# A mixture-of-experts block: the rows of each token's two lowest experts read back before the other six

### What does this kernel compute?

```python
logits = x @ gate_w.T                                  # 2048 tokens, 64 experts
topv, topi = jax.lax.top_k(logits, TOP_K)              # 8 experts a token
rw = jax.nn.softmax(topv.astype(jnp.float32), axis=-1)
W = zeros((N, E)).at[arange(N)[:, None], topi].set(rw)
gu = jnp.einsum('nh,eih->nei', x, gu_w)
gate, up = (gu[..., :I], gu[..., I:])                  # I = 128
inter_w = jax.nn.silu(gate) * up * W[:, :, None]
out = jnp.einsum('nei,ehi->nh', inter_w, dp_w)
out = out + sigmoid(x @ sh_gate1_w.T) * shared_expert(x)
x = x + gb * out
```

### Which lines change?

The picks of a token are now ordered by expert: the key is expert x 2,048 + rank, and the slot address is worked out of the eight chosen keys instead of all 64. Pick 7 is then the token's lowest expert and pick 6 its second lowest. The largest expert among all tokens' picks 7, and among all picks 6, is found. After the last weight load has been issued, SyncE waits until the tiles up to that expert are stored, and issues one read of 256 KB for each token tile and each of the two picks, into 32 buffers of their own. GpSimd adds the two rows of each token after its last gather. The read-back reads the other six rows, in halves of three, with five buffers instead of four; TensorE sums four of them, VectorE adds two, and GpSimd's sum.

```diff
-BACK = 4
-BY_PE = 6
+BACK = 5
+EARLY = 2
+LATE = TOPK - EARLY
+BY_PE = 4
...
-        back = [(front[:, i * TOPK * D:(i + 1) * TOPK * D] if i < 3 else wqkv[:, 0:TOPK * D])
-                .rearrange("p (k d) -> p k d", k=TOPK) for i in range(BACK)]
+        back = [(front[:, i * LATE * D:(i + 1) * LATE * D] if i < 3 else wqkv[:, (i - 3) * LATE * D:(i - 2) * LATE * D])
+                .rearrange("p (k d) -> p k d", k=LATE) for i in range(BACK)]
+        early = ([wo[:, i, :] for i in range(4)] + [xn[:, i, :] for i in range(4)] + [h2[:, i, :] for i in range(4)]
...
+        early = [early[k * TILES:(k + 1) * TILES] for k in range(EARLY)]
...
+            sp.wait_ge(s_far_e, 1)
+            for k in range(EARLY):
+                e = sp.value_load(far_e[k:k + 1, 0:1], min_val=1, max_val=EXPERTS)
+                tiles = sp.value_load(cum_i[0:1, bass.ds(e, 1)], min_val=1, max_val=EXPERT_TILES)
+                for landed in s_sc:
+                    sp.wait_ge(landed, ((tiles + (YBUFS - 1)) >> (YBUFS.bit_length() - 1)) * 16)
+                    apart(sp)
+                for g in range(TILES):
+                    sp.dma_start(early[k][g], y_view[g, :, TOPK - 1 - k, :]).then_inc(s_early[k], 16)
             sp.wait_ge(s_w, 16 * EXPERTS)
...
-                    ks = slice(h * TOPK // 2, (h + 1) * TOPK // 2)
+                    ks = slice(h * LATE // 2, (h + 1) * LATE // 2)
...
+            for k in range(EARLY):
+                pool.wait_ge(s_early[k], 16 * TILES)
+            for g in range(TILES):
+                pool.tensor_tensor(early[0][g], early[0][g], early[1][g], ALU.add).then_inc(s_esum, 1)
...
+            def spots(b, at, t):
+
+                step(t, ve.tensor_scalar(spot[:, at, :], ktop[:, b * TPB:(b + 1) * TPB, :][:, at, :], -1.0, None, ALU.add))
+                t.mark(ve.tensor_scalar(spot_p[:, at, :], spot[:, at, :], P - 1, 10, ALU.bitwise_and, ALU.logical_shift_left))
+                step(t, ve.tensor_scalar(spot_c[:, at, :], spot[:, at, :], 7, None, ALU.logical_shift_right))
+                ve.tensor_tensor(place[b % 2][:, at, :], spot_c[:, at, :], spot_p[:, at, :], ALU.bitwise_or).then_inc(s_place, 1)
...
-                t.mark(ve.tensor_scalar(flat(rank_p), flat(rank_i), P - 1, 10, ALU.bitwise_and, ALU.logical_shift_left))
-                step(t, ve.tensor_scalar(flat(rank_c), flat(rank_i), 7, None, ALU.logical_shift_right))
-                step(t, ve.tensor_tensor(flat(rank_c), flat(rank_c), flat(rank_p), ALU.bitwise_or))
-                step(t, ve.tensor_tensor(rank_c[:, :, :], rank_c[:, :, :],
-                                         first_col[:, :].unsqueeze(1).to_broadcast([P, TPB, EXPERTS]), ALU.bitwise_or))
+                step(t, ve.tensor_tensor(rank_c[:, :, :], rank_i[:, :, :],
+                                         first_row[:, :].unsqueeze(1).to_broadcast([P, TPB, EXPERTS]), ALU.bitwise_or))
...
+                    for k in range(EARLY):
+                        ve.max(far[:, k, :], ktop[:, :, TOPK - 1 - k]).then_inc(s_far, 1)
...
+            ve.wait_ge(s_farT, 1)
+            step(t0, ve.max(far_row[:, :], bank[6][0:EARLY, 256:256 + P]))
+            step(t0, ve.tensor_scalar(far_e[:, :], far_row[:, 0:1], float(TOKENS - 1), None, ALU.add))
+            ve.tensor_scalar(far_e[:, :], far_e[:, :], TOKENS.bit_length() - 1, None, ALU.logical_shift_right).then_inc(s_far_e, 1)
...
-                step(tf, ve.tensor_tensor(part[:, 6, :], part[:, 6, :], part[:, 7, :], ALU.add))
+                step(tf, ve.tensor_tensor(part[:, 4, :], part[:, 4, :], part[:, 5, :], ALU.add))
+                ve.wait_ge(s_esum, g + 1)
+                step(tf, ve.tensor_tensor(part[:, 4, :], part[:, 4, :], early[0][g], ALU.add))
...
+            pe.wait_ge(s_far, EARLY)
+            pe.transpose(bank[6][0:EARLY, 256:256 + P], far[:, :, 0], ident).then_inc(s_farT, 1)
```

More of the change, by code:

```diff
@@ L134, in build @@
         pair = sb("pair", [P, TILES, TOPK], I32)
-        first_col = sb("first_col", [P, EXPERTS], I32)
+        first_row = sb("first_row", [P, EXPERTS], I32)
         bqc = sb("bqc", [P, KC])
@@ L167, in build @@
         rank_i = sb("rank_i", [P, TPB, EXPERTS], I32)
-        rank_p = sb("rank_p", [P, TPB, EXPERTS], I32)
         rank_c = sb("rank_c", [P, TPB, EXPERTS], I32)
         key = sb("key", [P, TPB, EXPERTS])
-        ktop = sb("ktop", [P, TPB, TOPK])
+        ktop = sb("ktop", [P, TILES, TOPK])
+        spot = sb("spot", [P, TPB, TOPK], I32)
+        spot_p = sb("spot_p", [P, TPB, TOPK], I32)
+        spot_c = sb("spot_c", [P, TPB, TOPK], I32)
+        far = sb("far", [P, EARLY, TOPK])
+        far_row = sb("far_row", [EARLY, TOPK])
+        far_e = sb("far_e", [EARLY, 1], I32)
         place = [sb(f"place{i}", [P, TPB, TOPK], I32) for i in range(2)]
@@ L192, in build @@
         yb = [region[4][:, i * D:(i + 1) * D] for i in range(YBUFS)]
-        back = [(front[:, i * TOPK * D:(i + 1) * TOPK * D] if i < 3 else wqkv[:, 0:TOPK * D])
-                .rearrange("p (k d) -> p k d", k=TOPK) for i in range(BACK)]
+        back = [(front[:, i * LATE * D:(i + 1) * LATE * D] if i < 3 else wqkv[:, (i - 3) * LATE * D:(i - 2) * LATE * D])
+                .rearrange("p (k d) -> p k d", k=LATE) for i in range(BACK)]
+        early = ([wo[:, i, :] for i in range(4)] + [xn[:, i, :] for i in range(4)] + [h2[:, i, :] for i in range(4)]
+                 + [rows_a[:, i, :] for i in range(3)] + [rows_b[:, i, :] for i in range(2)] + [bias_kv[:, i, :] for i in range(2)]
+                 + [r[:, 2 * i:2 * i + 2, :].rearrange("p a c -> p (a c)") for r in (kcos, ksin) for i in range(2)]
+                 + [qcos[:, :], qsin[:, :], shared_act[:, :], shared_inter[:, :]]
+                 + [shared_w[:, i * D:(i + 1) * D] for i in range(3)] + [region[5][:, i * D:(i + 1) * D] for i in (2, 3)])
+        early = [early[k * TILES:(k + 1) * TILES] for k in range(EARLY)]
+        assert all(len(e) == TILES for e in early)
         modr = [h2[0:BATCH, 0:3, :], h2T[0:BATCH, 0:3, :]]
@@ L313, in build @@
         s_fl = [[sem(f"s_fl{i}a"), sem(f"s_fl{i}b")] for i in range(BACK)]
+        s_far = sem("s_far")
+        s_farT = sem("s_farT")
+        s_far_e = sem("s_far_e")
+        s_early = [sem(f"s_early{k}") for k in range(EARLY)]
+        s_esum = sem("s_esum")
         s_ft = sem("s_ft")
@@ L478, in _ @@
             pool.iota(pair[:, :, :], pattern=[[P * TOPK, TILES], [1, TOPK]], base=0, channel_multiplier=TOPK).then_inc(s_fill, 1)
-            pool.iota(first_col[:, :], pattern=[[SLOT_COLS, EXPERTS]], base=0, channel_multiplier=0).then_inc(s_fill, 1)
+            pool.iota(first_row[:, :], pattern=[[TOKENS, EXPERTS]], base=0, channel_multiplier=0).then_inc(s_fill, 1)
             PRES = 2 * TPB
@@ L910, in places @@
                 for i in range(TPB):
-                    c = t.mark(ve.max(ktop[:, i, :], key[:, i, :]))
+                    c = t.mark(ve.max(ktop[:, b * TPB + i, :], key[:, i, :]))
+                ve.wait_ge(s_vd, c)
                 if b >= 2:
                     ve.wait_ge(s_scat[b % 2], 16 * TOPK * TPB * (b // 2))
-                ve.wait_ge(s_vd, c)
-                ve.tensor_scalar(place[b % 2][:, :, :], ktop[:, :, :], -1.0, None, ALU.add).then_inc(s_place, 1)
+                spots(b, slice(0, TPB), t)
                 assert t.n == VD, t.n
@@ L999, in places_half @@
                     ve.nop().then_inc(s_rd, 1)
[L1000 to L1004, removed]
+                step(t, ve.tensor_tensor(rank_c[:, at, :], rank_i[:, at, :],
+                                         first_row[:, :].unsqueeze(1).to_broadcast([P, HT, EXPERTS]), ALU.bitwise_or))
                 ve.scalar_tensor_tensor(out=key[:, at, :], in0=rank_c[:, at, :], scalar=1.0, in1=mask[:, at, 1:EV],
@@ L1008, in places_half @@
                 for i in range(TPB)[at]:
-                    c = t.mark(ve.max(ktop[:, i, :], key[:, i, :]))
+                    c = t.mark(ve.max(ktop[:, b * TPB + i, :], key[:, i, :]))
                 ve.wait_ge(s_vd, c)
-                ve.tensor_scalar(place[b % 2][:, at, :], ktop[:, at, :], -1.0, None, ALU.add).then_inc(s_place, 1)
+                spots(b, at, t)
             VC = 3 + 3 * TPB
@@ L1190, in _ @@
                 ve.wait_ge(s_fl[g % BACK][1], 16 * (g // BACK + 1))
-                step(tf, ve.tensor_tensor(part[:, 6, :], part[:, 6, :], part[:, 7, :], ALU.add))
+                step(tf, ve.tensor_tensor(part[:, 4, :], part[:, 4, :], part[:, 5, :], ALU.add))
+                ve.wait_ge(s_esum, g + 1)
+                step(tf, ve.tensor_tensor(part[:, 4, :], part[:, 4, :], early[0][g], ALU.add))
                 ve.wait_ge(s_ft, g + 1)
-                step(tf, ve.tensor_tensor(part[:, 6, :], part[:, 6, :], bank[g % BACK][:, :], ALU.add))
-                step(tf, ve.tensor_tensor(part[:, 6, :], part[:, 6, :], rows_g[:, g // TPB, :], ALU.mult))
-                ve.tensor_tensor(x_at(g), x_at(g), part[:, 6, :], ALU.add).then_inc(s_fo, 1)
```

(7 more changed lines are left out.)

### Where does the old version spend its time?

How to read it: one execution, slowest core, us unless ns; L and a number is a source line. 1 busy time by engine, 2 the same in 40 slices (tenths; PEclk the granted TensorE clock), 3 DMA queues, 4 the chain that set the end, 5 groups by cost and what they waited for, 6 DMA issues and landing times.

```text
span 1048.6 us, 18741 instructions
## 1 busy us (share of the span) xinstructions
PE 954.9 (91%) x3629; PEld 581.6 (55%) x3630; DVE 533.4 (51%) x1384; ACT 276.5 (26%) x792; POOL 559.8 (53%) x532
## 2 busy tenths in 40 slices
PE   5999989889989853899999999999999999995997
PEld 1434534444343521677777777777777777762433
DVE  2773685875865673244444444444444444432544
ACT  2012312213121210233333333333333333330000
POOL 0413544773875775566666666666666666661000
PEclk9999999989989967899999999999999999997999
DMA  8832020011001023477676777767677677526997
GB/s 328 312 94 95 1 66 31 0 41 55 1 6 60 0 76 111 141 238 235 218 247 226 236 273 248 268 223 247 226 249 261 235 229 245 193 88 279 421 423 318
DMA packets 62596, 189.94 MB, mean 181 GB/s; under 512 B 18742, under 2 KB 19382, under 8 KB 58344
## 3 DMA queue, kind: packets, MB, share of 16 engines
q1 hardware_dynamic: 32472, 118.18, 30.4%
q0 software_dynamic: 30096, 71.43, 21.7%
HBM read 157.34 MB, written 51.49 MB: 199 GB/s over the span
## 4 chain that ended last, share of the span: by engine, by line
PE 73%; DVE 7%; DMA 4%; POOL 3%; issue 3%; DVEq 0%; ACT 0%; SPq 0%; POOLq 0%
PE bank L1450 27%; PE bank L1458 14%; PE bank L1445 7%; PE bank L1510 5%; PE bank L1242 5%; PE bank L1287 5%; PE bank L1253 4%; POOL slot_table L508 3%; DMA wqkv<-y_rows 3%; PE bank L1347 2%; PE bank L1465 2%; PE bank L1311 1%; PE bank L1264 1%; DVE seen L1034 1%; DVE front L835 1%
## 5 line engine op out<-in xcount | busy, mean ns | idle before, releaser
L1450 PE MATMUL bank<-wqkv,h2T 128*128 x1280 | 305.3, 381 | 0.0
L1450 PEld LDWEIGHTS bank<-wqkv,h2T 128*128 128x128 f32 x1280 | 231.3, 191 | 26.1
L560 POOL DMA_INDIRECT y_rows<-front,sid x160 | 164.6, 1029 | 138.8 <-issue 91.7
L550 POOL DMA_INDIRECT front<-h_rows,gid x165 | 169.9, 1030 | 64.0 <-issue 49.8
L1458 PE MATMUL bank<-wqkv,front 128*128 x320 | 166.5, 602 | 8.1 <-issue 6.0
L508 POOL DMA_INDIRECT slot_table<-pair,place x128 | 129.6, 1012 | 62.1 <-issue 33.9
L716 ACT ACTIVATE h2T<-bank 128x512 f32<-128x512 f32 x161 | 96.1, 597 | 199.5 <-PE bank L1445 199.5
L1145 DVE SCALAR_TENSOR_TENSOR front<-bank,wgt,front 128x128 f32<-128x128 f32 x160 | 56.1, 351 | 164.0 <-ACT front L722 164.0
L1445 PEld LDWEIGHTS bank<-const,front 128*128 128x128 f32 x644 | 80.7, 142 | 104.0 <-issue 99.8
L1242 PE MATMUL bank<-wqkv,front 128*128 128x512 f32 x256 | 119.5, 618 | 20.1 <-DVEq L834 13.2
L1153 DVE COPY front<-bank 128x512 f32<-128x512 f32 x160 | 110.6, 691 | 46.8 <-PE bank L1458 33.1
(11 more groups left out here) (206 smaller groups left out, 907.8 us busy)
## 6 DMA issues: line engine op xcount, KB each, us to landing
wqkv<-in_experts SPq DMA_DIRECT2D x64, 768.0 KB
front<-y_rows SPq DMA_DIRECT2D x24, 1024.0 KB, 13.4
wqkv<-y_rows SPq DMA_DIRECT2D x8, 1024.0 KB, 15.5
front<-in_w_mod SPq DMA_DIRECT2D x6, 1024.0 KB, 11.2
x<-in_x SPq DMA_DIRECT2D x4, 1024.0 KB, 11.5
h_rows<-h SPq DMA_DIRECT2D x4, 1024.0 KB, 4.5
out_dram<-x SPq DMA_DIRECT2D x16, 256.0 KB, 15.0
rows_a<-mod_rows SPq DMA_DIRECT2D x12, 256.0 KB, 3.5
```

What stands on the lines that cost most here:

```text
L550: pool.indirect_dma_start(out=xg[s], out_offset=None, in_=h2_rows[:, :], in_offset=bass.IndirectOffsetOnAxis(ap=gid[:, s:s + 1], axis=0), ...
L560: pool.indirect_dma_start(out=y_rows[:, :], out_offset=bass.IndirectOffsetOnAxis(ap=sid[:, s:s + 1], axis=0), in_=yb[s % YBUFS], in_offset ...
L1450: mm = pe.matmul(bank[2 + s % 2][:, 0:GU], xT[s % 4][:, k, :], wqkv[:, bass.ds(w + k * GU, GU)], start=(k == 0), stop=(k == KC - 1))
```

### How fast was the old version?

| | before |
|---|---|
| median of 3 runs | 1052.43 us (1050.02 to 1053.04) |
| profiled execution's own time | 1050.83 us |
| its span | 1048.6 us |
| granted TensorE clock, mean | 0.963 |
| TensorE matmul busy | 954.9 us, 91% |
| VectorE busy | 533.4 us, 51% |
| GpSimd busy | 559.8 us, 53% |
| DMA | 189.94 MB, mean 181 GB/s |

### Did it help?

The kernel now needs 1.7% less time.

The kernel after takes 1034.17 us (median of 9 runs, 1030.13 to 1038.99) against 1053.03 us before (10 runs, 1050.02 to 1056.29): the ratio is 0.9826, 95% interval 0.9806 to 0.9847, so 1.7% faster, clear of the noise. The predicted 1031 us would have been about 2%.

The account below looks back on a forecast made before the run. The prediction took the DMA engines to bound the read-back, with TensorE nearly as full. Savings of 19.9 us of reads and 1.8 us after the last landing, other terms roughly cancelling, were summed as -21.5 us, to 1031 us, range 1026 to 1040.

Parts of the forecast that it names:

- the DMA sets the pace, and a quarter of the reads is worth 19.9 us: Read-back: DMA needs 4.3 us a tile, TensorE 3.4, VectorE 3.5; 8.4 MB fewer reads at 422 GB/s save 19.9 us.
- less is left to do after the last landing: End of the read-back: TensorE's 5.4 us after the last landing shrink by a third, 1.8 us more saved.
- The prediction's sum: Whole kernel: all terms together give -21.5 us, to 1031 us.
- the early reads fit beside the last tiles, at no cost to them: Behind the last weight load, 904 us: 19.9 us of reads fit into an estimated 25 us of full DMA time.
- the wait for the tiles had ended by then: At the early reads' issue, 904 us: the largest expert needed should be below number 60, so its tiles are stored.
- milder case: Early reads in 2 KB pieces slow the last tiles' gathers or run below 422 GB/s; part of the gain is lost.
- 32 issues take 11 us: Issue queue of the early reads, otherwise idle: 32 x 0.36 us, about 11 us.
- the place computation and the new plan operations cancel: Plan and place computation: the shorter place computation and the added plan operations roughly cancel.
- TensorE might stay at half clock: Read-back: TensorE stays at 1.2 GHz, 16 tiles of 8 matmuls take 110 us, ending near 1068; chance 0.04.

### Why was the prediction right?

**The main cause.** The kernel is faster because 8.4 MB of reads left a stage in which the DMA engines were full, for a stretch in which they had been largely idle, and because TensorE's share of the sum was cut with them. Before, two engines were at their limit in the read-back. TensorE was busy without a gap from 960 to 1000 us, and from there on each token tile took 5.57 us, of which 5.39 were matmuls and 0.18 a wait for the DMA, whose share was 1.01 to 1.02 throughout. Now a token tile takes 4.4 us, with 3.67 us of matmuls, and the DMA share is 1.02. Each half of the change alone gives nothing. With the 32 reads put back behind the last store, and TensorE's sum kept at four rows, the kernel took 1056.1 us. With the reads early, and TensorE summing all six remaining rows, it took 1052.5 us, and 192 matmuls ran without a gap for 85.09 us. Before the change it took 1053.03 us, with both parts 1034.17 us. Both of these runs kept the fifth buffer, so that alone isn't the gain; whether the two parts need it was not tried.

**That the DMA sets the pace, and a quarter of the reads is worth 19.9 us: held.** The prediction set the DMA at 4.3 us a tile, with TensorE at 3.4 and VectorE at 3.5 below it. Measured were 4.4 us for the DMA's pace and 3.67 for TensorE. From 960 to 1020 us the DMA share was 1.02 at 418 to 420 GB/s and TensorE was busy 83% of the last 20 us of that. From the first read to the landing of the last tile's first half it was 87.4 us (950.98 to 1038.4) and is 67.5 us (954.82 to 1022.3), 19.9 us less. VectorE's 3.5 us a tile held only from about 980 us on, once GpSimd's sums were done; while they ran, a tile took it 6.7 us (969.61 to 976.30), more than the DMA's 4.4. VectorE then worked off the delay without a pause, and the DMA share stayed at 1.02.

**That less is left to do after the last landing: held.** Forecast were 1.8 us, the third of TensorE's work that is cut. Each token tile is read in two halves. The last one shows what is left, in TensorE's sum, which starts when the first half has landed, and VectorE's first addition, which starts when the second has; first before:

```profile
1038.55 5.39 PE L1510 MATMUL bank<-wqkv,const 128*128 128x512 f32 x12 [0.19 <-DMA wqkv<-y_rows]
...
1040.88 0.69 DVE L1191 TENSOR_TENSOR wqkv<-wqkv 128x512 f32<-128x512 f32 x1 [0.27 <-DMA wqkv<-y_rows]
```

and after:

```profile
1022.46 3.67 PE L1554 MATMUL bank<-front,const 128*128 128x512 f32 x8 [0.68 <-DMA front<-y_rows]
...
1024.74 0.69 DVE L1231 TENSOR_TENSOR front<-front 128x512 f32<-128x512 f32 x1 [0.71 <-DMA front<-y_rows]
```

TensorE's piece is 1.7 us shorter. From the landing of the first half to the end it was 10.2 us and is 8.5 us, 1.7 less. In this profile TensorE's sum is done just as VectorE's two additions end, and the chain of waits goes through VectorE; with the gathers issued seven tiles ahead it goes through TensorE's 3.69 us, and 8.5 us are left as well. Together the stage from the last store's landing fell from 97.8 to 76.1 us, by 21.7 us, and 19.9 + 1.8 us are 21.7. The prediction's sum says 21.5, a little less than its own terms.

**That the early reads fit beside the last tiles, at no cost to them: the step that was off.** They fit: the first was issued at 906.9 us, 1.8 us after the last weight load, and with all tiles already stored the same step took 1.7 us, so the wait for the tiles had ended by then, as forecast. The DMA share is back to 0.23 in the window from 940 us, well before the last store. But the prediction's sum put nothing on the tiles, and told the cost only as a milder case. By their semaphores, the gathers issued from 907 to 935 us took 5.4 to 7.3 us to land instead of 2.1 to 3.6, and the stores issued from 908 to 934 us 5.6 to 7.6 instead of 2.3 to 2.8. TensorE three times stood before a gather that hadn't landed. The timeline of the kernel after shows TensorE's first and last gate-up of the last twelve tiles, the three waits between, and GpSimd's issue (POOL) of the gather that was waited for longest:

```profile
904.66 1.89 PE L1494 MATMUL bank<-wqkv,h2T 128*128 x8
...
913.86 0.66 PE L1489 MATMUL bank<-const,front 128*128 128x128 f32 x4 [0.18 <-DMA front<-h_rows,gid]
...
917.65 0.66 PE L1489 MATMUL bank<-const,front 128*128 128x128 f32 x4 [0.42 <-DMA front<-h_rows,gid]
...
926.72 1.02 POOL L578 DMA_INDIRECT front<-h_rows,gid  x1 [2.49 <-ACT wgt L763]
...
932.88 0.66 PE L1489 MATMUL bank<-const,front 128*128 128x128 f32 x4 [1.84 <-DMA front<-h_rows,gid]
...
942.90 1.89 PE L1494 MATMUL bank<-wqkv,h2T 128*128 x8
```

TensorE was done with what came before at 931.04 us, 4.3 us after that gather was issued; the gather needed 6.1. (Before the change the gather at the same place had 4.3 us too, and needed 3.3.) In the program a gather stands five tiles ahead, but GpSimd issues it only behind the stores that come first, and stood idle for 2.5 us before this one, as it did before the change; what was left of the lead was little more than the 3.1 us of one tile. From the first of these gate-ups to the last it is 38.24 us for eleven tiles, where the kernel before took 35.07 (903.92 to 938.99). Ahead of them, from the first gate-up on, the two kernels took 478.0 and 478.1 us, so the whole loss lies here. The 3.2 us are the early reads': with the reads behind the last store the same tiles took 35.06 us. And they are lost by the waits for gathers: with the reads early but the gathers issued seven tiles ahead instead of five, it was 35.07 us, though the whole kernel, at 1032.09 us, gained only 2.1 us by that, within the noise. The Trainium skill, in "DMA: Bandwidth & Descriptors", section "Queues, rings and completion order", says that each DMA engine takes turns between the queues that have work for it, packet by packet. The trace agrees so far: the gathers, in another queue, were slowed to 5.4 to 7.3 us but weren't held until the 30 us of early reads were through.

**That 32 issues take 11 us: too low, without cost.** SyncE needed from 906.9 to 931.1 us, 24 us: half of the issues took over 0.5 us and single ones up to 1.6 us while the DMA engines were full. The last read was still in before the tiles ended (about 941 us).

**That the place computation and the new plan operations cancel: not settled.** The first gate-up starts 0.8 us later, but in the five kernels profiled it lay between 424.36 and 428.43 us, and the four that hold the change differ from each other by 4.1 us there. A difference of 0.8 says nothing.

**That TensorE might stay at half clock: didn't happen.** The granted clock was 0.50 from 955 to 960 us, after 5 us in which TensorE was busy for 0.63 us, 0.87 over 960 to 978 us, and 1.00 from 978 us on, with TensorE busy 85% of the time.

All in all, in the two profiles: -21.7 us in the read-back as forecast, +3.1 in the tiles that the sum had left out, +0.8 ahead of them, which is within the scatter. The measured 1034.17 us are 3 us over the predicted 1031, about the cost that was left out, and inside the range.

### What carries over to other kernels?

Where a stage is bound by one engine and another is a few per cent below it, price both before moving work. Here moving a quarter of the bytes alone took 3.4 us off the stage (94.4 us instead of 97.8) and nothing off the kernel, shortening TensorE's sum alone took nothing off either, and both took 21.7 us off the stage and 19 off the kernel. A transfer moved into a stretch where the DMA engines idle isn't free for what runs there: look at how long before its use each indirect load of that stretch is really issued, and give it more lead. Two tiles more took away the 3.2 us of waiting here, though the kernel's time doesn't show it clear of the noise.

### What was not expected of the hardware?

VectorE and GpSimd slowed each other while GpSimd's sums ran. The timeline of VectorE in the kernel after, from a stretch with both at work to one with VectorE alone:

```profile
969.61 1.75 DVE L1231 TENSOR_TENSOR front<-front 128x512 f32<-128x512 f32 x1
971.39 1.64 DVE L1233 TENSOR_TENSOR front<-front,wo 128x512 f32<-128x512 f32 x1
973.07 0.69 DVE L1235 TENSOR_TENSOR front<-front,bank 128x512 f32<-128x512 f32 x1
...
976.30 1.75 DVE L1231 TENSOR_TENSOR front<-front 128x512 f32<-128x512 f32 x1
978.09 0.69 DVE L1233 TENSOR_TENSOR front<-front,wo 128x512 f32<-128x512 f32 x1
```

and of GpSimd:

```profile
957.98 1.25 POOL L614 TENSOR_TENSOR wo<-wo,kcos 128x512 f32<-128x512 f32 x1
...
969.10 1.71 POOL L614 TENSOR_TENSOR h<-h,shared_w 128x512 f32<-128x512 f32 x1
```

An addition of two operands in SBUF went from 0.69 to 1.64 or 1.75 us, one with an operand in PSUM (`bank`) stayed at 0.69, and GpSimd's addition went from 1.25 to 1.71. It cost no time that shows, since the DMA share stayed at 1.02 from 960 to 1020 us. That the five buffers covered it is likely, but no run shows it. The Trainium skill, in "SBUF — State Buffer", section "Who interferes with whom", says that a VectorE instruction with two SBUF inputs contends with a GpSimd instruction that reads SBUF, and one with at most one, outside the modes that use both ports, doesn't. The trace agrees on both, with 1.64 to 1.75 us against 0.69.

Reads of 256 KB in pieces of 2 KB, 16 KB apart, ran at 382 GB/s with the DMA engines full, where the six rows of a token, in pieces of 6 KB, ran at 420 with the writes of the output among them. Whether the size of the pieces or of the transfers makes the difference was not tried.
